# Differential attention with a routed feed-forward network: weighing four slots in one piece, four score bands, routed pieces of 128 tokens, and a new start and end

**Profiler page.** The page is one execution under the profiler, slowest core; times in us unless marked ns, Lnnn a source line. Parts: engine busy times, 40 slices in busy tenths (PEclk is TensorE's granted clock), DMA queues, the critical chain, the costliest instruction groups (busy, mean ns, idle before and its releaser), DMA issues.

```text
span 637.0 us, 11099 instructions
## 1 busy us (share of the span) xinstructions
PE 605.0 (95%) x3570; PEld 335.5 (53%) x3570; DVE 484.8 (76%) x1017; ACT 411.3 (65%) x820; POOL 237.0 (37%) x306
## 2 busy tenths in 40 slices
PE   7899989999999999999999999999999999999883
PEld 6475445544545455555555555556555555554342
DVE  6978958888787887778777787778777787777473
ACT  4632546666666677767777677767677776766671
POOL 7850054666866032233233242233232342232101
PEclk9655979999999999999999999999999999998897
DMA  6892321231123413362243513462243513105520
GB/s 192 189 154 78 89 77 43 89 103 43 49 91 99 129 35 99 102 173 60 86 121 101 146 37 103 117 168 63 86 112 95 150 41 114 48 15 143 170 82 17
DMA packets 54561, 62.26 MB, mean 98 GB/s; under 512 B 6856, under 2 KB 38600, under 8 KB 54504
## 3 DMA queue, kind: packets, MB, share of 16 engines
q1 hardware_dynamic: 49640, 51.68, 30.1%
q0 software_dynamic: 4544, 9.35, 4.5%
q10 hardware_dynamic: 320, 0.52, 0.4%
HBM read 27.50 MB, written 16.59 MB: 69 GB/s over the span
## 4 chain that ended last, share of the span: by engine, by line
PE 85%; DVE 7%; ACT 3%; issue 2%; DMA 1%; POOL 1%; ACTq 0%; SPq 0%; DVEq 0%; POOLq 0%
PE O L1061 19%; PE ST L1049 18%; PE F L1095 16%; PE F L1107 9%; PE S L1030 8%; PE F L1079 2%; PE F L1001 2%; DVE rowmax L787 2%; PE F L977 2%; PE F L1017 2%; ACT probs L608 1%; PE ST L1030 1%; PE F L954 1%; DVE hid L814 1%; DVE hid L807 1%
## 5 line engine op out<-in xcount | busy, mean ns | idle before, releaser
L787 DVE TENSOR_REDUCE rowmax<-S 128x1 f32<-128x512 f32 x490 | 315.5, 683 | 73.5 <-PE S L1030 71.2
L608 ACT ACTIVATE probs<-ST 128x512 f32<-128x512 f32 x490 | 265.9, 596 | 93.4 <-PE ST L1049 89.4
L1030 PE MATMUL S<-kop,qop 62*128 62x512 f32 x490 | 198.3, 479 | 5.4 <-DMA kop<-kparts 2.8
L1049 PE MATMUL ST<-qop,kop 64*128 64x512 f32 x490 | 186.6, 457 | 8.2 <-ACT probs L608 4.0
L1049 PEld LDWEIGHTS ST<-qop,kop 64*128 64x128 f32 x490 | 74.9, 187 | 104.8 <-ACT probs L608 61.7
L439 POOL DMA_INDIRECT yt<-ysb,xst x78 | 78.4, 1005 | 132.2 <-DMA yt<-ysb,xst 119.4
L1061 PE MATMUL O<-probs,vop 128*32 128x512 f32 x1024 | 127.0, 615 | 0.0
L1030 PEld LDWEIGHTS S<-kop,qop 62*128 62x128 f32 x490 | 79.8, 191 | 17.7 <-DVE rowmax L787 13.7
L1095 PE MATMUL F<-xsT,wrt_all 128*128 128x256 f32 x312 | 88.2, 405 | 0.0
L428 POOL DMA_INDIRECT xs<-xn,slot_i x64 | 62.2, 972 | 30.8 <-DVE rowmax L787 18.7
L1095 PEld LDWEIGHTS F<-xsT,wrt_all 128*128 128x128 f32 x312 | 52.8, 189 | 31.6 <-issue 27.5
(11 more groups left out here) (144 smaller groups left out, 566.6 us busy)
## 6 DMA issues: line engine op xcount, KB each, us to landing
wrt_all<-in_wexp SPq DMA_DIRECT2D x39, 384.0 KB, 3.2
qop<-qparts SPq DMA_DIRECT2D x64, 128.0 KB
kop<-kparts SPq DMA_DIRECT2D x60, 128.0 KB
xs<-xst SPq DMA_DIRECT2D x13, 387.0 KB, 5.4
xst<-xs SPq DMA_DIRECT2D x39, 129.0 KB, 3.1
base<-in_x SPq DMA_DIRECT2D x8, 256.0 KB, 4.3
qop<-yt SPq DMA_DIRECT2D x8, 256.0 KB, 4.8
kop<-yt SPq DMA_DIRECT2D x8, 256.0 KB, 5.1
```

The costliest lines, as they stand in the source:

```text
L608: A(probs[:, n % NP, :], st_bank(n)[:, :], ACT.Exp, scale=SCALE).then_inc(s_p, 1)
L787: V.reduce_max(rowmax[hf][:, 1 - k % 2, q // 2 % HC, (2 * q + k // 2) % QT:(2 * q + k // 2) % QT + 1], s_bank(n)[:, :], AX).then_inc(s_mx, 1)
L1030: mm(s_bank(n)[:, :], qop[b % 2][at:at + TERMS, c, t * P:(t + 1) * P], kop[b % 2][at:at + TERMS, c, :], start=True, stop=True, tile_positi ...
L1049: mm(st_bank(n)[:, :], kop[b % 2][at:at + BAND, c, t * P:(t + 1) * P], qop[b % 2][at:at + BAND, c, :], start=True, stop=True, tile_positio ...
```

**Timings so far.**

| what | value |
|---|---|
| median of the runs | 638.66 us |
| profiled execution: its time, its span | 638.76 us, 637.0 us |
| mean granted TensorE clock | 0.947 |
| busy: TensorE, its weight loads | 605.0 us (95%), 335.5 us (53%) |
| busy: VectorE, ScalarE, GpSimd | 484.8 us (76%), 411.3 us (65%), 237.0 us (37%) |
| mean DMA | 98 GB/s, 62.26 MB |
| row maximum on VectorE, exponential on ScalarE | 683 ns, 596 ns each |

**Reference program.**

```python
# x: (8, 512, 128); 8 heads of 16; 8 routed experts, top 2, one shared; FF 256
def attn(x, Wq, Wk, Wv, norm_w, Wo, bo, dw):
    qs = (x @ Wq.T).reshape(b, s, H, 2, F)          # F = 8: two maps per head
    ks_ = (x @ Wk.T).reshape(b, s, H, 2, F)
    vs = (x @ Wv.T).reshape(b, s, H, DH)
    scores = jnp.einsum('bqhif,bkhif->ibhqk', qs, ks_) * F ** -0.5
    atts = jax.nn.softmax(scores, axis=-1)
    att = atts[0] - dw * atts[1]
    o = jnp.einsum('bhqk,bkhe->bqhe', att, vs)
    rms = jax.lax.rsqrt(jnp.mean(o * o, axis=(-2, -1), keepdims=True) + eps)
    return ((o * rms * norm_w).reshape(b, s, e) @ Wo.T + bo) * (1.0 - dw)

def ffn(xf, Wg, Ws1, Ws3, Ws2, We1, We3, We2):      # xf: 4096 tokens
    gates = jax.nn.sigmoid(xf @ Wg)
    vals, idx = jax.lax.top_k(gates, 2)
    vals = vals / vals.sum(axis=-1, keepdims=True)
    w = jnp.zeros((T, E)).at[jnp.arange(T)[:, None], idx].add(vals)
    shared = silu(xf @ Ws1) * (xf @ Ws3) @ Ws2
    h = silu(einsum('td,edf->tef', xf, We1)) * einsum('td,edf->tef', xf, We3)
    return (shared + einsum('tef,efd,te->td', h, We2, w)) / 3

xn = layernorm(x)
x = x + attn(xn, ...) + ffn(xn, ...)
```

**Patch.**

- Scores take bands of 32 rows (8 features by 4 part products, all rows used), four side by side. The two rows that subtract the maximum leave the operands; a second product (`subtract_max`, 2 rows, accumulating in the same bank) does it, from a tensor `mop` and a tensor of ones. The fills of the unused rows with zeros, and the rows of ones, go.
- Order: in each slot, at its second and fourth step, TensorE does two ST, two S, then the two subtractions. Before, ST and S alternated at each of four steps.
- The weighing is done at every fourth slot for the four slots before (2 before), with 18 probability tiles instead of 12.
- Routed rows are padded to pieces of 128 tokens; a routed tile has two pieces, each with weights of its own (two loads of 384 KB). There are 36 routed tiles instead of 39, at slots 38 to 108 (before 36 to 112). The shared tiles all stand at slots 0 to 34 (before three of them stood at 116, 122 and 126).
- The gate product is done twice for four sequences each (four column bands, then transposes) instead of once for each sequence.
- The routing steps come some slots later; the S banks of the first 11 slots are a ring of five.
- The end: the rows of experts are loaded to other buffers, one sequence a slot, and combined from slot 117 on; the last unpacking is VectorE's instead of GpSimd's; the last output is stored in two halves; TensorE does idle products (`keep_busy`) at the start (115 instead of 80) and near the end (28 and 10).

```diff
-    PARTS, BAND, STEP = 2, 64, 8
-    TERMS = BAND - PARTS
-    COLS = HM // 2
+    PARTS, BAND, BANDS = 2, 32, 4
+    STEP = PARTS * PARTS
+    COLS = HM // BANDS
     HC = COLS // 2
     GROUPS = HM // 4
     QUADS = GROUPS * QT
     SLOTS = BATCH * QUADS
     SCALE = float(FD) ** -0.5
     LN_EPS, RMS_EPS = 1e-5, 2.0 ** -23
-    VW, NP = 32, 12
+    VW, NP = 32, 18
     TOK = 256
     SH_TILES = BATCH * SEQ // TOK
-    RT_TILES = BATCH * SEQ * TOPK // TOK + E - 1
+    PIECES = BATCH * SEQ * TOPK // P + E
+    RT_TILES = PIECES * P // TOK
     TILES = SH_TILES + RT_TILES
     ROWS = RT_TILES * TOK
-    CMAX = BATCH * SEQ // TOK
+    CMAX = BATCH * SEQ // P
     NW = 3
     POST = 7
 
     LEAD = 11
-    RT_AT = [36 + 2 * r for r in range(RT_TILES)]
-    SH_AT = [0, 2, 4, 6, 8, 10, 12, 14, 18, 22, 26, 30, 34, 116, 122, 126]
+    RT_AT = [38 + 2 * r for r in range(RT_TILES)]
+    SH_AT = [0, 2] + list(range(8, 36, 2))
     TILE_AT = sorted(SH_AT + RT_AT)
     LOAD_Y0 = RT_AT[-1] + 5
-    COMBINE_AT = [LOAD_Y0 + 2 + b for b in range(BATCH - 1)] + [SLOTS]
+    COMBINE_AT = [SLOTS - LEAD + b for b in range(BATCH)]
     NORM_AT = [None, None] + [x - 13 for x in range(2, BATCH)]
+    Z_AT = [-7, -3]
     PREFIX_AT = 4
-    SCAT0 = 7
-    FILLS, FILL_ROWS, FILL_EARLY = 13, 6, 6
+    SCAT0 = 9
+    FILLS, FILL_ROWS, FILL_EARLY = 12, 6, 6
     RING4 = 4 * (SLOTS - LEAD)
     W = D + 1
     NX = 4
 
-    q_places, k_places = ((0, 4), (1, 5)), ((0, 1), (4, 5))
...
+    def weigh_at(slot):
+        return slot - slot % QT + QT, 1
...
         def s_bank(n):
-            return S[n % 2] if n >= 4 * LEAD or n % 4 < 2 else ST[n % 2]
+            return S[n % 2] if n >= 4 * LEAD else (S[0], S[1], ST[0], ST[1], O)[n % 5]
...
             def lay_m(n):
-                par, hf = n // 2 % 2, n % 2
+                hf = n % 2
                 sp.wait_ge(s_mc, n + 1)
-                for h in range(2):
-                    at, src = h * BAND + TERMS, h * PARTS * HC
-                    sp.dma_start(qop[par][at:at + PARTS, HC * hf:HC * hf + HC, :].bitcast(f32),
-                                 mrows[n % 2][src:src + PARTS * HC, :]).then_inc(s_ml[hf], 16)
+                if n >= 2:
+                    sp.wait_ge(s_st, 32 * (n - 1))
+                for a in range(PARTS):
+                    src = a * BANDS * HC
+                    sp.dma_start(mop[a::BAND, HC * hf:HC * hf + HC, :].bitcast(f32),
+                                 mrows[n % 2][src:src + BANDS * HC, :]).then_inc(s_ml[hf], 16)
 
             def load_tile(r):
                 if r == 0:
                     sp.wait_ge(s_rt, R_LOAD)
-                e = sp.value_load(jidx[0:1, r:r + 1], min_val=0, max_val=E - 1)
                 if r >= NW:
                     sp.wait_ge(s_y, tile_of(r - NW) + 1)
-                sp.dma_start(wrt[r % NW][:, :], wexp[bass.ds(e, 1), :, :].rearrange("e p f -> (e p) f")).then_inc(s_wl[r % NW], 16)
+                for i in range(2):
+                    e = sp.value_load(jidx[0:1, 2 * r + i:2 * r + i + 1], min_val=0, max_val=E - 1)
+                    sp.dma_start(wrt[2 * (r % NW) + i][:, :], wexp[bass.ds(e, 1), :, :].rearrange("e p f -> (e p) f")).then_inc(s_wl[r % NW], 16)
                 if r == 0:
                     sp.wait_ge(s_sc, 16 * TOPK * NT)
                 if r >= NX:
                     sp.wait_ge(s_ys[1], 16 * (r - NX + 1))
-                sp.dma_start(xst[r % NX][:, :, :], xs[TOK * r:TOK * r + TOK, :].rearrange("(p s) d -> p s d", s=2)).then_inc(s_xl[r % NX], 16)
+                sp.dma_start(xst[r % NX][:, :, :], xs[TOK * r:TOK * r + TOK, :].rearrange("(s p) d -> p s d", p=P)).then_inc(s_xl[r % NX], 16)
 
             def load_y(b):
                 if b == 0:
                     sp.wait_ge(s_ys[1], 16 * RT_TILES)
...
-                if s == 2 and 1 <= b:
+                if s == 2 and 1 <= b < BATCH:
                     unpack(b - 1, 3)
...
-                    act.wait_ge(s_av, slot - 2)
+                    act.wait_ge(s_av, (n - NP) // 4 + 1)
                 A(probs[:, n % NP, :], st_bank(n)[:, :], ACT.Exp, scale=SCALE).then_inc(s_p, 1)
 
-            def gate_exp(b0, b1, bank):
-                act.wait_ge(s_z, b1)
-                A(eg[:, QT * b0:QT * b1, :].rearrange("p i e -> p (i e)"), bank[:, 0:(b1 - b0) * QT * E], ACT.Exp, scale=-1.0).then_inc(s_eg, 1)
+            def copy_z(g):
+                act.wait_ge(s_z, g + 1)
+                if g:
+                    act.wait_ge(s_zt, g)
+                A(nT[:, :], F[1][:, :], ACT.Copy).then_inc(s_zc, 1)
+
+            def gate_exp(g):
+                act.wait_ge(s_zt, g + 1)
+                rows = eg[:, NT // 2 * g:NT // 2 * (g + 1), :].rearrange("p (j t) e -> p j t e", t=QT)
+                A(rows, F[1][:, :].rearrange("p (t j e) -> p j t e", t=QT, j=4)[:, :, :, 0:E], ACT.Exp, scale=-1.0).then_inc(s_eg, 1)
 
             def copy_prefix():
...
+            def unpack_last():
+                n, b, g = GROUPS * BATCH - 1, BATCH - 1, GROUPS - 1
+                inv = o_inv[n % 2]
+                odd = inv[:, :, :].rearrange("p t (h i) -> p t h i", i=MAPS)[:, :, :, 1]
+                dve.wait_ge(s_inv, n + 1)
+                dve.wait_ge(s_un, 3 * n)
+                V.tensor_scalar(odd, odd, ndw[:, 0:1], None, ALU.mult).then_inc(s_un, 1)
+                dve.wait_ge(s_un, 3 * n + 1)
+                V.tensor_tensor(o_sc[n % 2][:, :, :, :], o_all[n % 2][:, :, :, 0:DH],
+                                inv[:, :, :].unsqueeze(3).to_broadcast([P, QT, 4, DH]), ALU.mult).then_inc(s_un, 1)
+                dve.wait_ge(s_un, 3 * n + 2)
+                both = o_sc[n % 2][:, :, :, :].rearrange("p t (h i) e -> p t h i e", i=MAPS)
+                V.tensor_tensor(o_n[b % 2][:, :, 2 * DH * g:2 * DH * (g + 1)].rearrange("p t (h e) -> p t h e", h=2),
+                                both[:, :, :, 0, :], both[:, :, :, 1, :], ALU.add).then_inc(s_un, 1)
...
-            V.memset(kop[0][:, :, :].bitcast(f32), 0.0).then_inc(s_pads, 1)
-            V.memset(oT[0][0:PARTS, :], 1.0).then_inc(s_ones, 1)
...
-            def do_z(b):
-                bank = O if b < 2 else claim(1, s_eg, b)
-                pe.wait_ge(s_xTc, b + 1)
+            def do_z(g):
+                bank = claim(1, s_zc, g + 1)
+                pe.wait_ge(s_xTc, 4 * (g + 1))
+                for j in range(4):
+                    last = mm(bank[VW * j:VW * (j + 1), :], wg[:, :], xT[:, 4 * g + j, :], start=True, stop=True, tile_position=(0, VW * j))
+                last.then_inc(s_z, 1)
+
+            def turn_z(g):
+                bank = claim(1, s_eg, g + 1)
+                pe.wait_ge(s_zc, g + 1)
                 for t in range(QT):
-                    at = (QT * (b if b < 2 else 0) + t) * E
-                    last = mm(bank[:, at:at + E], xT[:, b, t * P:(t + 1) * P], wg[:, :], start=True, stop=True)
-                last.then_inc(s_z, 1)
+                    last = tr(bank[:, t * P:(t + 1) * P], nT[:, t * P:(t + 1) * P], ident[:, :])
+                last.then_inc(s_zt, 1)
 
             def do_prefix():
                 bank = claim(0, s_pc, 1)
@@ -989,8 +1024,8 @@
                 bank = claim(2, s_mc, n + 1)
...
-                elif n >= 4:
+                elif n >= 4 * LEAD:
                     pe.wait_ge(s_mx, n - 3)
-                c, t, at = q // 2, (2 * q + k // 2) % QT, (1 - k % 2) * BAND
-                mm(s_bank(n)[:, :], qop[b % 2][at:at + TERMS, c, t * P:(t + 1) * P], kop[b % 2][at:at + TERMS, c, :],
+                elif n >= 5:
+                    pe.wait_ge(s_mx, n - 4)
+                c, t, at = q // QT, q % QT, (k + 2) % BANDS * BAND
+                mm(s_bank(n)[:, :], qop[b % 2][at:at + BAND, c, t * P:(t + 1) * P], kop[b % 2][at:at + BAND, c, :],
                    start=True, stop=True, tile_position=(at, 0)).then_inc(s_s, 1)
 
...
-                c, t, at = 2 * (q // 4) + k // 2, q % 4, k % 2 * BAND
+                c, t, at = q // QT, q % QT, k * BAND
                 mm(st_bank(n)[:, :], kop[b % 2][at:at + BAND, c, t * P:(t + 1) * P], qop[b % 2][at:at + BAND, c, :],
-                   start=True, stop=True, tile_position=(at, 0)).then_inc(s_st, 1)
+                   start=True, stop=False, tile_position=(at, 0))
+
+            def subtract_max(slot, k):
+                n, c, at = 4 * slot + k, slot % QUADS // QT, k * BAND
+                mm(st_bank(n)[:, :], ones_r[at:at + PARTS, :], mop[at:at + PARTS, c, :],
+                   start=False, stop=True, tile_position=(at, 0)).then_inc(s_st, 1)
...
-            def weights(j):
+            def weights(j, i):
                 r = routed(j)
-                return wsh if r is None else wrt[r % NW]
+                return wsh if r is None else wrt[2 * (r % NW) + i]
...
-                    last = mm(bank[:, c * TOK:(c + 1) * TOK], weights(j)[:, at:at + P], tokens(j), start=True, stop=True)
+                    if routed(j) is None:
```

(102 more changed lines are left out.)

79 lines of the change are left out of this document (36 added, 43 removed).

**Forecast.** TensorE was taken to set the time where the change acts. Terms of -11 (tiles), -3 and -4 (start), -2 (end) and +9 us (stall) summed to -11 us, giving 628 us, range 606 to 650.

**Outcome.** Change in run time: +13.0%.

The changed kernel takes 722.7 us (median of 10 runs, 718.02 to 730.69) against 638.74 us: 1.130 times as long, 95% interval 1.126 to 1.135. The ratio is of its eight fast runs (median 720.0 us, mean 722.3), without the two that took 728.91 and 730.69 us. The prediction was 628 us, 606 to 650. The profiled execution of the changed kernel took 737.81 us at a mean granted clock of 0.829, longer and at a lower clock than each of the ten timed runs (0.843 to 0.862), so stretches of it overstate the median's loss by about 15 us.

A forecast was written before the change was run, and what follows sets the result against it.

The forecast's parts named there:

- TensorE sets the time, in bursts coupled to ScalarE and VectorE: Where the change acts: TensorE busy throughout 300 to 500 us, two banks per score kind making it wait 30.9 us.
- A score burst keeps its 0.67 us: Score bursts: 0.67 us to the weighing stays, as four overlapping products are followed by two subtracting products.
- Three routed tiles fewer, 11 us: Routed expert tiles: three of 39 go, each 3.8 us of TensorE products and transposes, so 11 us off.
- The pieces of 128 tokens cost nothing: Up products of routed tiles: eight instructions in 128-token pieces still take about 1.1 us.
- The start, 7 us: Kernel start: about 3 us off for the dropped fill, 4 us credited for packed gate products.
- The end, 2 us: Kernel end: moving unpacking off GpSimd, 0.63 us for one step, gives 2 us.
- The stall in the empty gap, 9 us: Gap left by the second weighing: TensorE waits for exponentials and maxima, 0.3 us per four slots, 32 times, 9 us lost.
- strongest way to the other side: Same empty gap: full 1.2 us in each of 32 groups, 38 us instead of 9, giving 657 us; slower had 0.30.

**Why the prediction was wrong.**

It foresaw a gain of 11 us and found a loss of 84 us. The main cause is TensorE's granted clock, which the prediction left out of its sum: in the profiled executions the kernel before spends 67 us of 637 at the half level (1.2 GHz), the changed one 252 us of 736. What depresses it are two parts of the change together, and each was tested by itself. The weighing of four slots in one piece leaves one gap without work between two score bursts (a burst is two ST, two S and now two subtracting products); twelve idle products there, in time that was idle anyway, took 32 us off (722.7 to 690.7 us). And the score bursts use fewer rows of the array; making the subtracting products 32 rows high instead of 2, with zeros, took 33 us off (722.7 to 689.9 us). The two gains overlap, since either suffices to hold the clock from slot 12 to 112 at 0.97 or more, against 0.89; both at once weren't run. The second loss is a stall: in the gap TensorE waits for the exponentials, 27 us in all.

Step by step:

- **TensorE sets the time, in bursts coupled to ScalarE and VectorE.** Right, but the step treated its speed as given. Because TensorE bounds nearly the whole kernel, whatever moves its clock moves the time: VectorE and ScalarE did the same work in the same busy time (483.0 for 484.8 us, 413.9 for 411.3 us). The proof given for the coupling was misread: the 30.9 us of waits in 300 are those of the weight loads, which run beside the products. The products themselves waited 1.1 us from 200 to 500 us in the kernel before, and 10.7 us in the changed one.
- **A score burst keeps its 0.67 us.** Right: 0.67 us with four bands and two subtracting products, and with the weighing of two slots put back a pair of slots takes 8.70 us for 8.67. The Trainium skill's page "TensorEngine Tiling (Array Packing)", section "Theoretical Speedup", states up to 4x for a small dimension of 32 or less, and up to 2x for 64 or less. The trace agrees as far as the second step goes: four products of 32 rows take 0.33 us where four of 62 or 64 rows took 0.67, half the time; the two subtracting products behind them take the other 0.33 us. What the step missed is that equal length isn't equal use: the old burst is four products over 62 or 64 rows, the new one four over 32 and two over 2.
- **Three routed tiles fewer, 11 us.** The term was too large. It took the whole of a tile's products, 3.8 us. But in a pair of slots without a tile TensorE waits for exponentials, and the kernel before shows 7.12 us for such a pair against 8.67 us with a tile. With three tiles moved from its last slots to slots 16, 20 and 24 the kernel before grew by 1.4 us for each in the stretch they came to and shrank by 2.5 us for each at the end. From these figures three tiles among the others are worth an estimated 4.5 us, and only if the clock holds.
- **The pieces of 128 tokens cost nothing.** Right: 1.16 us for 1.13 us an up product, and no wait for weights though 72 loads of 384 KB replace 39.
- **The start, 7 us (no fill with zeros, packed gate products).** The first exponential's product came 5.2 us earlier (53.5 for 58.7 us), near the forecast. It was gone by slot 12: 120.2 us with the weighing of two slots against 121.3, and 128.1 as changed, as the clock stood at half for most of slots 2 to 11, where the two tiles of slots 4 and 6 had gone. The gain is there when the clock is: with the weighing of two slots, 117.7 us with those tiles put back, and 113.8 with subtracting products of 32 rows.
- **The end, 2 us (the last unpacking moved off GpSimd).** Wrong in sign. From slot 128 on the kernel with the weighing of two slots takes 15.4 us for 15.1 before, so the 2 us did not come even there. From slot 112 on the changed kernel takes 86.5 us for 75.0, with four tiles fewer, at a clock of 0.70 for 0.90. It isn't the place of the tiles alone: in the kernel before they could go from there and the last part became 7.4 us shorter. With the new bursts and no tiles the clock falls (0.70), and with the tiles put back it still stood at 0.83, with 82.5 us. Idle products there, with the weighing of two slots, brought it to 0.94 but gave 6 us only.
- **The stall in the empty gap, 9 us (0.3 us for each four slots, where TensorE waits for the exponentials).** Named with the right mechanism and sized at a third. At full clock a group of four slots took 1.2 us longer in the group shown and 1.08 us on the mean of 25, 27.0 us in all. The prediction's strongest way to the other side, 1.2 us in each of 32 groups, was near its size by luck: it was worked out as two row maxima less a burst, which is 2 x 0.68 - 0.67 = 0.7 us, and it is the exponentials that the gap waits for. Alone it would have ended at 657 us, still 66 us short of the measured time. The 0.3 us had no reason given: the gap before was filled by 1.9 us of weighing, and nothing was put into it.

The way from 638.7 to 722.7 us by runs: putting the weighing of two slots back takes 59.9 us off. By stretches of the profiled executions, slots 12 to 112 lose 42.0 us to the clock, 27.0 us to the stall, and 11.5 us that stay with the weighing of two slots (8.0 of them in slots 12 to 36, which have five more tiles). That execution is 15 us over the median; by the medians the filled gap gave 32 us for the clock. Of the 24 us that remain with the weighing of two slots, 15.3 go when the subtracting products are made 32 rows high. About 9 us are left then: 8.0 in slots 12 to 36 with their five more tiles, 4.7 after slot 112, still at clock 0.76, and 3.4 between, less the 7.5 us that the start gains.

Left open: how rows and idle time are weighed against each other; whether data in the added rows would hold the clock better than zeros; how much the new order of the products, two ST and two S together, adds to the fall of the clock; and the weighing of four slots in the kernel before, which wasn't tried.

**What to carry to other kernels.**

In a kernel bound by TensorE, read a change for what it does to TensorE's use between its dense pieces, not only for the sum of its work: here, collecting dense work into one large piece left a thin stretch behind it, and there both the waits for PSUM banks and the half clock appeared. A rewrite that needs fewer rows at equal length gains no time and may lose clock; rows of zeros in the same product cost no time here (0.40 us for a pair of subtracting products with 2 rows and with 32). Price removed work by what the stretch looks like without it (7.12 us against 8.67 us here), not by its own duration.

**What the runs showed of the hardware that was not expected.**

- Product length did not depend on rows (an ST product took 0.49 to 0.50 us with 64 rows and with 32), but the granted clock did: half the rows, 12 us slower; 30 added rows of zeros, 15 and 33 us faster.
- Four bands of 32 rows halved four score products, 0.67 to 0.33 us; with 32 rows in bands of 64 they took 0.66 us.
- Extra products can shorten a kernel: twelve for each four slots, 0.77 us in all, took 32 us off.
- A kernel near the edge spreads: the changed one took 718.02 to 730.69 us in ten timed runs, at mean clocks of 0.843 to 0.862, and 737.81 us at 0.829 in the profiled one; the kernel before took 637.38 to 640.3.
